# A diagonal LSTM on one core: x + h of the narrow steps formed by an accumulating DMA

## The diff under test

The blocks 0 to 4 and 27 to 30 of each chain (18 in all) are no longer added by VectorE. GpSimd, when the block's last h is written, issues a DMA that reads h_out and adds it to x_raw on the chip; the block's store waits for that DMA. h_out has two places, taken in turn by the blocks added in this way, and VectorE waits, ahead of the first h of a block, for the DMA that last read the place. A block that is added step by step uses place 0 and waits for both blocks before it, which concerns block 5 and block 31. Block 31 is now added step by step. To make room, the float32 identity lies in the weights' input buffer and is written after the weights' transposes.

```diff
--- before.py
+++ after.py
@@ -145,15 +145,20 @@
     return i, bounds[i], bounds[i + 1] - bounds[i]
 
 
-def one_add(k):
+def by_dma(k):
 
     t0, n, _, _ = BLOCKS[k]
-    return small(t0) and small(t0 + n - 1)
+    return small(t0) and small(t0 + n - 1) and k + 1 < NBLK
+
+
+def dma_adds_to(k):
+
+    return sum(by_dma(j) for j in range(k % XBUF, k + 1, XBUF))
 
 
 def adds_to(k):
 
-    return sum(1 if one_add(j) else BLOCKS[j][1] for j in range(k + 1))
+    return sum(BLOCKS[j][1] for j in range(k + 1) if not by_dma(j))
 
 
 def diagonal_lstm_program(nc, x, x_diag, w_all, b_is, b_ss, ident16, group_mean, out_diag):
@@ -186,7 +191,7 @@
         stats = sb("stats", [P, 2, CHUNKS, 6], F32)
         half = sb("half", [P, B], F32)
         early_sigmoid = sb("early_sigmoid", [P, 1], F32)
-        ident32 = sb("ident32", [P, P], F32)
+        ident32 = w_nat[:, 0, 0, :]
         minus_shift = sb("minus_shift", [P, len(SCALAR_STATS)], F32)
         squares = sb("squares", [P, len(SCALAR_STATS), HALVES], F32)
         power2 = sb("power2", [P, len(SCALAR_STATS), 2], F32)
@@ -202,7 +207,7 @@
 
         h_hi = sb("h_hi", [P, CH + 1, (H + 2) * B], F16)
         h_lo = sb("h_lo", [P, CH + 1, (H + 2) * B], F16)
-        h_out = sb("h_out", [P, CH, Q * SLOT + B], F32)
+        h_out = sb("h_out", [P, CH, 2, Q * SLOT + B], F32)
         cell_g = sb("cell_g", [P, CH + 1, 2, B * (H + 1)], F32)
         fio = sb("fio", [P, CH, 3, B * H], F32)
 
@@ -236,6 +241,7 @@
         s_norm_act = [sem(f"x_normalised_by_scalar_{c}") for c in range(CH)]
         s_xhi = [sem(f"x_hi_ready_{c}") for c in range(CH)]
         s_xlo = [sem(f"x_lo_ready_{c}") for c in range(CH)]
+        s_added = [[sem(f"out_added_by_dma_{c}_{j}") for j in range(XBUF)] for c in range(CH)]
         s_out = [sem(f"out_added_{c}") for c in range(CH)]
         s_pre = [sem(f"gate_sum_{g}") for g in "figo"]
         s_fig = sem("gates_f_i_g")
@@ -275,9 +281,9 @@
         def h_columns(c, t, n):
 
             k, _ = place(t)
-            if one_add(k):
-                return step_columns(h_out[:, c], t, n)
-            return h_out[:, c, 0:n]
+            if by_dma(k):
+                return step_columns(h_out[:, c, k % 2], t, n)
+            return h_out[:, c, 0, 0:n]
 
         block = ctx.enter_context(nc.Block())
 
@@ -300,7 +306,10 @@
                 sp.dma_start(x_raw[:, c, j, 0:n], x_diag[c, :, OFFSET[k]:OFFSET[k + 1]]).then_inc(s_x[c][j], 16)
 
             def store(c, k):
-                sp.wait_ge(s_out[c], adds_to(k))
+                if by_dma(k):
+                    sp.wait_ge(s_added[c][x_buffer(c, k)], 16 * dma_adds_to(k))
+                else:
+                    sp.wait_ge(s_out[c], adds_to(k))
                 size = OFFSET[k + 1] - OFFSET[k]
                 sp.dma_start(out_diag[c, :, OFFSET[k]:OFFSET[k + 1]],
                              x_raw[:, c, x_buffer(c, k), 0:size]).then_inc(s_store[c][x_buffer(c, k)], 16)
@@ -491,6 +500,11 @@
                     last = nc.vector.tensor_tensor(coming_state(h_hi, t), spread(o[:, n - 1:n]),
                                                    spread(tanh[:, n - 1:n]), ALU.mult)
                 last.then_inc(s_hhi, 1)
+                k, i = place(t)
+                if i == 0:
+                    for j in (k - 2, k - 1):
+                        if j >= 0 and by_dma(j) and (j % 2 == k % 2 or not by_dma(k)):
+                            dve.wait_ge(s_added[c][x_buffer(c, j)], 16 * dma_adds_to(j))
                 nc.vector.tensor_tensor(h_columns(c, t, n), o, tanh, ALU.mult).then_inc(s_h, 1)
 
             def h_low(u, c, t):
@@ -504,17 +518,10 @@
                 last.then_inc(s_hlo, 1)
 
             def add_x(c, t):
-                k, i = place(t)
-                t0, n, _, _ = BLOCKS[k]
-                here = x_raw[:, c, x_buffer(c, k)]
-                if not one_add(k):
-                    m = pixels(t)
-                    out, h = step_columns(here, t, m), h_columns(c, t, m)
-                elif i + 1 == n:
-                    size = OFFSET[k + 1] - OFFSET[k]
-                    out, h = here[:, 0:size], h_out[:, c, 0:size]
-                else:
+                k, _ = place(t)
+                if by_dma(k):
                     return
+                out, h = step_columns(x_raw[:, c, x_buffer(c, k)], t, pixels(t)), h_columns(c, t, pixels(t))
                 nc.vector.tensor_tensor(out, out, h, ALU.add).then_inc(s_out[c], 1)
                 added[c] += 1
 
@@ -558,7 +565,7 @@
                     normalise_first(c, k + 1, *share)
                 elif u < LEAD:
                     late_chunks(1)
-                if u > 0 and UNITS[u - 1][0] == c:
+                if u > 0 and UNITS[u - 1][0] == c and added[c]:
                     dve.wait_ge(s_out[c], added[c])
                 h_high(u, c, t)
                 if u > 0:
@@ -689,9 +696,8 @@
             nc.scalar.activation(w_split[:, 0], w_nat[:], ACT.Identity, scale=up[:, 0:1])
             nc.scalar.activation(w_nat[:], w_nat[:], ACT.Identity, scale=up[:, 0:1]).then_inc(s_whi, 1)
             wt = w_t[:].rearrange("p l g s i -> p (l g s i)")
-            act.wait_ge(s_consts, 32)
-            nc.scalar.copy(ident32[:], ident[:]).then_inc(s_ident, 1)
             act.wait_ge(s_wtrans, 1)
+            nc.scalar.copy(ident32, ident[:]).then_inc(s_ident, 1)
             for n in range(3):
                 nc.scalar.copy(wt[:, 1024 * n:1024 * n + 1024], banks[0][n][:].bitcast(F16))
             nc.scalar.copy(bias_t[:].rearrange("p g i -> p (g i)"),
@@ -737,8 +743,20 @@
             nc.gpsimd.tensor_tensor(w_split[:, 1].rearrange("p g s i -> p (g s i)"),
                                     w_nat[:].rearrange("p g s i -> p (g s i)"),
                                     w_split[:, 0].rearrange("p g s i -> p (g s i)"), ALU.subtract).then_inc(s_wsplit, 1)
+            def add_block(u, c, k):
+
+                size = OFFSET[k + 1] - OFFSET[k]
+                pool.wait_ge(s_h, u + 1)
+                nc.gpsimd.dma_start(x_raw[:, c, x_buffer(c, k), 0:size], h_out[:, c, k % 2, 0:size],
+                                    accum_op=ALU.add).then_inc(s_added[c][x_buffer(c, k)], 16)
+
             start(0)
-            start(1)
+            for u, (c, t) in enumerate(UNITS):
+                if (c, t) == (1, 0):
+                    start(1)
+                k, i = place(t)
+                if by_dma(k) and i + 1 == BLOCKS[k][1]:
+                    add_block(u, c, k)
 
         @block.tensor
         def _(pe):
@@ -770,7 +788,7 @@
                     pe.wait_ge(s_act_moments, number - 2)
                 if part % (CHUNKS // PIECES) == 0:
                     pe.wait_ge(s_stage[m % STAGES][part // (CHUNKS // PIECES)], 16 * (m // STAGES + 1))
-                last = nc.tensor.matmul(banks[1][number % 3][:, 0:SUB], ident32[:], image_ap(m, part * SUB, SUB),
+                last = nc.tensor.matmul(banks[1][number % 3][:, 0:SUB], ident32, image_ap(m, part * SUB, SUB),
                                         start=part == 0, stop=part + 1 == CHUNKS)
                 if part + 1 == CHUNKS:
                     last.then_inc(s_columns, 1)
```

## What the kernel has to compute

```python
i_s = einsum('oi,bihw->bohw', w_is, skew(group_norm(x))) + b_is    # row r shifted right by r: 127 columns
def step(h, c, i_s_t):                                             # one column, 64 rows
    h_shift = h moved down by one row
    gates = i_s_t + w_ss[..., 0] @ h_shift + w_ss[..., 1] @ h + b_ss
    o, f, i = sigmoid(...); g = tanh(...)
    c = f * c + i * g
    h = o * tanh(c)
out = x + unskew(all h)
```

## Baseline

| what | value |
|---|---|
| median of three runs | 1155.44 us |
| the profiled execution: its time / its span | 1154.16 / 1152.3 us |
| busy, whole span | PE 1088.0, VectorE 946.4, ScalarE 731.8, GpSimd 13.7 us |
| 110 to 130 us (20 us): busy PE / VectorE | 18.19 / 16.78 us |
| 130 to 150 us (20 us): busy PE / VectorE | 19.29 / 18.24 us |
| 150 to 200 us (50 us): busy PE / VectorE | 48.86 / 45.51 us |
| 300 to 900 us (600 us): busy PE / VectorE | 597.38 / 483.23 us |
| 1080 to 1120 us (40 us): busy PE / VectorE | 39.36 / 34.30 us |
| 1120 to 1152 us (32 us): busy PE / VectorE | 25.10 / 23.17 us |
| L518, the add of h to x, all 196 | 98.2 us busy, mean 501 ns |

### Its profile

One profiled execution on the slowest core, in us unless ns is written; L12 is line 12 of the kernel. 1 busy time (PEld: TensorE's weight loads), 2 busy tenths in 40 slices (PEclk: granted clock), 3 DMA queues, 4 the chain that ended last, 5 costly groups with the idle time before them and its releaser, 6 DMA issues.

```text
span 1152.3 us, 23467 instructions
## 1 busy us (share of the span) xinstructions
PE 1088.0 (94%) x9548; PEld 752.6 (65%) x9548; DVE 946.4 (82%) x2336; ACT 731.8 (64%) x1417; POOL 13.7 (1%) x13
## 2 busy tenths in 40 slices
PE   1497999999999999999999999999999999999997
PEld 1155889988776655555444444555566677899996
DVE  8786999999888887886886868787887877888887
ACT  2275677877776665655565556565666777788654
POOL 3000000000000000000000000000000000000000
PEclk9698999999999999999999999999999999999998
DMA  9985121222211312113012021203021022121110
GB/s 361 408 328 177 55 86 66 74 84 92 102 49 63 119 58 81 51 67 138 1 69 105 32 94 40 96 29 115 1 106 72 26 87 79 58 72 52 44 57 30
DMA packets 28475, 107.18 MB, mean 93 GB/s; under 512 B 4048, under 2 KB 6736, under 8 KB 27344
## 3 DMA queue, kind: packets, MB, share of 16 engines
q1 hardware_dynamic: 28368, 105.69, 25.1%
HBM read 70.06 MB, written 35.62 MB: 92 GB/s over the span
## 4 chain that ended last, share of the span: by engine, by line
PE 74%; DVE 15%; issue 6%; ACT 3%; DMA 2%; SPq 0%; POOLq 0%; POOL 0%; DVEq 0%
PE gate L842 33%; PE gate L828 24%; PE gate L846 8%; PE gate L848 8%; DVE fio L476 2%; DVE h_hi L489 2%; DVE x_lo L450 2%; DVE stats L357 2%; DVE cell_g L478 2%; ACT cell_g L631 2%; DVE h_lo L500 1%; DVE h_out L494 1%; DMA stage<-in_x 1%; DVE x_raw L518 1%; DVE x_norm L445 1%
## 5 line engine op out<-in xcount | busy, mean ns | idle before, releaser
L842 PE MATMUL gate<-h_hi,w_t 128*128 128x384 f16 (+60 forms) x4032 | 548.9, 275 | 6.5 <-DVE h_hi L491 2.6
L618 ACT ACTIVATE fio<-gate,bias,down 128x392 f32<-128x392 f32 (+59 forms) x510 | 306.1, 634 | 230.8 <-PE gate L848 228.5
L842 PEld LDWEIGHTS gate<-h_hi,w_t 128*128 128x128 f16 x4032 | 322.3, 98 | 146.1 <-DVE h_hi L489 6.3
L828 PE MATMUL gate<-x_hi,w_t 128*128 128x8 f16 (+54 forms) x2032 | 357.8, 274 | 0.0
L828 PE MATMUL gate<-x_lo,w_t 128*128 128x8 f16 (+54 forms) x1016 | 267.6, 274 | 0.0
L476 DVE TENSOR_TENSOR fio<-fio,cell_g 128x752 f32<-128x752 f32 (+61 forms) x254 | 176.1, 693 | 106.6 <-ACT cell_g L618 95.2
L846 PE MATMUL gate<-h_lo,w_t 128*128 128x384 f16 (+60 forms) x1008 | 243.5, 275 | 3.9 <-DVE h_lo L500 2.6
L848 PE MATMUL gate<-h_lo,w_t 128*128 128x384 f16 (+60 forms) x1008 | 243.2, 275 | 0.0
L828 PEld LDWEIGHTS gate<-x_hi,w_t 128*128 128x128 f16 x2032 | 177.1, 98 | 70.5 <-issue 3.6
L489 DVE TENSOR_TENSOR h_hi<-fio,cell_g 128x376 f16<-128x376 f32 (+61 forms) x254 | 108.8, 428 | 69.1 <-ACT cell_g L631 63.5
L631 ACT ACTIVATE cell_g<-cell_g 128x376 f32<-128x376 f32 (+61 forms) x254 | 105.7, 416 | 84.9 <-DVE cell_g L478 84.0
(11 more groups left out here) (78 smaller groups left out, 443.9 us busy)
## 6 DMA issues: line engine op xcount, KB each, us to landing
stage<-in_x SPq DMA_DIRECT2D x48, 512.0 KB, 12.3
x_raw<-in_x SPq DMA_DIRECT2D x16, 512.0 KB, 15.3
x_raw<-in_x_diag SPq DMA_DIRECT2D x4, 1024.0 KB, 4.8
out_diag<-x_raw SPq DMA_DIRECT2D x4, 1024.0 KB, 4.2
x_raw<-in_x_diag SPq DMA_DIRECT2D x4, 960.0 KB, 4.5
out_diag<-x_raw SPq DMA_DIRECT2D x4, 960.0 KB, 3.7
x_raw<-in_x_diag SPq DMA_DIRECT2D x4, 896.0 KB, 4.4
out_diag<-x_raw SPq DMA_DIRECT2D x4, 896.0 KB, 4.2
```

Source lines behind the costliest of these rows:

```text
L618: last = nc.scalar.activation(out, banks[c][g][:, 0:n], func, bias=bias[:, g:g + 1], scale=down[:, 0:1])
L828: last = nc.tensor.matmul(out[g][:, 0:m], w_t[:, l, g, IS, :], moving, start=not small(t) and number == 0, stop=t == 0 and number == 2, sk ...
L842: nc.tensor.matmul(out[g], w_t[:, l, g, part, :], h_hi[:, c, a + shift:a + shift + n], start=False, stop=False, skip_group_check=True)
```

## Measured

About level: a run takes 0.19% less time than it did.

The changed kernel takes 1153.03 us (median of 19 runs, 1151.5 to 1154.11), the kernel before 1155.03 us (19 runs, 1153.13 to 1157.68). The ratio is 0.9981, 95% interval 0.9975 to 0.9988: faster by 2.2 us (1.4 to 2.9); the medians differ by 2.0 us. The profiled execution has a span of 1150.5 us, for 1152.3 us before.

A forecast was written before the change was run, and what follows sets the result against it. TensorE was taken as the limit over most of the span, with the change acting at both ends, late on through VectorE. The terms -3.6 +0.5 +1.8 +0.4 -1.3 sum to -2.2 us: 1153.2 us, range 1150.5 to 1158.5 us.

The forecast's parts named there:

- the adds in the end: From about 1094 us, adds of blocks 27 to 30 lie in VectorE's chain of waits, 4.3 us; 3.6 us comes back.
- the wait ahead of block 5: Ahead of block 5 the gap is about 5 us; waiting for the accumulating DMA costs perhaps 0.4 us in all.
- its chances: Whole kernel: faster by over 0.2% 0.44, within 0.2% 0.27, slower by over 0.2% 0.29.
- Block 31's small adds: At block 31, two whole-block adds give way to eight small ones, costing about +0.5 us.
- The wait ahead of block 31: Before block 31, a DMA of estimated 4 us against 2.1 us available stalls VectorE about 1.8 us, once.
- The removed adds at the start: Between 70 and 165 us some 5 us of VectorE is freed; TensorE's little idle time limits the gain to 1.3 us.
- The strongest way to the other side: Accumulating DMA of 8 to 10 us: waits ahead of blocks 31 and 5 cost 6 and about 5 us; near 1161 us.

## Review

### Why the prediction was right, and where its terms were off

**Main cause of the measured outcome.** The block adds left VectorE, and at both ends of the kernel the chain of waits runs largely through VectorE: 48% of it from 121 to 205 us (TensorE 30%) and 76% from 1095 us on, but 6% between. That gave back 4.35 us, 1.54 us at the start (read from 121 us on) and 2.81 us in the end. The change then lost 2.8 us of it again in two waits of VectorE for the accumulating DMA, ahead of blocks 5 and 31 of chain 0. VectorE stands idle 1.31 us and 1.37 us there, and this costs 1.37 us and 1.45 us. The measured gain is 2.2 us (ratio 0.9981, 0.9975 to 0.9988). With the waits alone taken away, by letting the step-by-step blocks write h to the other place, the kernel took 1149.95 us, ratio 0.9959 (0.9947 to 0.9972). With neither adds, DMAs nor waits in the 18 blocks it took 1149.96 us, so the DMAs cost nothing beyond the two waits.

These figures are leads. A unit is one step of one chain (254 in all, in the same order in every kernel), and the lead of a kernel at a unit is how much earlier than the kernel before it starts to write that unit's h_out.

**The sum and the direction held.** Forecast were 1153.2 us and a gain of 2.2 us; 1153.03 us was measured. In the traces, from the point where the images are loaded, the gain is 0.17 + 1.38 = 1.55 us; the difference of the profiled spans is 1.8 us. That the sum came out so close is partly luck. Two terms were too favourable, by 0.8 us (the adds in the end) and 1.0 us (the wait ahead of block 5); three were too cautious, by 0.5, 0.35 and 0.2 us. The forecast also started from the 1155.44 us of three runs, where 19 runs give 1155.03 us. And its chances don't go with its sum: a gain of 2.2 us is 0.19%, within 0.2%, which was given 0.27, less than the 0.44 for a larger gain; measured was 0.19% (0.12 to 0.25%).

**What the block adds give back in the end: 3.6 us forecast, 2.8 us measured.** It was said that the adds of blocks 27 to 30 are 4.3 us of the chain of waits and that most comes back. By the lead at each unit, with the same gains in the kernel without the waits, the two adds of 0.74 us gave back 0.80 us together, those of 0.60 us 0.95 us, those of 0.47 us 0.69 us, and those of 0.33 us 0.41 us (this last read with the waits away). Each later add gives back 0.12 to 0.13 us less than its time in the chain. The reason is seen in two rows of VectorE's timeline. h_lo reads h_out, and in the changed kernel, with nothing between them, it starts 0.22 us after it:

```profile
1137.34 0.19 DVE L508 TENSOR_TENSOR h_out<-fio,cell_g 128x40 f32<-128x40 f32 x1
1137.56 0.20 DVE L514 TENSOR_TENSOR h_lo<-h_out,h_hi 128x40 f16<-128x40 f32 x1
```

The kernel before, at the same unit, has the other chain's block add in that gap, and h_lo starts 0.45 us after h_out. So an add of 128x256, 0.42 us long and 0.34 us to the next start, lengthens the unit by 0.23 us only (0.20 us by the lead):

```profile
1140.09 0.19 DVE L494 TENSOR_TENSOR h_out<-fio,cell_g 128x40 f32<-128x40 f32 x1
1140.20 0.42 DVE L518 TENSOR_TENSOR x_raw<-x_raw,h_out 128x256 f32<-128x256 f32 x1
1140.54 0.19 DVE L500 TENSOR_TENSOR h_lo<-h_out,h_hi 128x40 f16<-128x40 f32 x1
```

For block 27 the adds' return is smaller still (0.31 and 0.49 us of 0.74 us). The chain of waits is still TensorE's up to 1096 us in the changed kernel, which would explain the lower return of the first; no run separates it.

**Block 31's small adds: +0.5 us forecast, 0 measured.** They fall wholly into the same gap. With an add of 128x32 between them, h_lo starts 0.22 us after h_out, as without:

```profile
1141.17 0.18 DVE L508 TENSOR_TENSOR h_out<-fio,cell_g 128x32 f32<-128x32 f32 x1
1141.28 0.19 DVE L525 TENSOR_TENSOR x_raw<-x_raw,h_out 128x32 f32<-128x32 f32 x1
1141.39 0.19 DVE L514 TENSOR_TENSOR h_lo<-h_out,h_hi 128x32 f16<-128x32 f32 x1
```

From its second unit on the lead stays at 1.70 to 1.71 us through all of block 31. The span ends 1.8 us earlier, so what follows the last h_out, where the two whole-block adds stood, brings 0.1 us.

**The wait ahead of block 31: 1.8 us forecast, 1.45 us measured.** The mechanism is the one named: chain 0's first h of block 31 waits for the DMA that reads block 30's h, and chain 1's wait runs in its shadow. From the end of the last h_out to the next it took 3.7 us, of which 0.28 us pass until GpSimd starts and 3.31 us from there to landing; 4 us were estimated. The time that VectorE had anyway between the two was 2.3 us, for 2.1 us. (4 less 2.1 is 1.9, not the 1.8 of the sum.) GpSimd's own instruction is 0.86 us of it (timeline of GpSimd, changed kernel):

```profile
1136.59 0.86 POOL L750 DMA_DIRECT2D x_raw<-h_out  x1 [9.08 <-DVE h_out L508]
```

The Trainium skill, DMA: Bandwidth & Descriptors, section "Latency and other measured facts", gives about 1 us for the first byte of a DMA whose descriptors GpSimd writes; the 0.86 us of the instruction is near it, though no row here shows the first byte.

**The wait ahead of block 5: 0.4 us forecast, 1.37 us measured. This is the step that failed.** It was said that the gap between block 4's last h and block 5's first is about 5 us, and that the wait costs perhaps 0.4 us in all. Both sides of it were off. The gap was counted from the start of that last h; from its end, with the adds gone, it is 4.1 us. And from there to the next h it took 5.5 us, of which the DMA, of 320 KB, is 5.09 us; 4 us were estimated. (4 us within a gap of 5 us would have been no wait at all; the 0.4 us was an allowance.) The chain of waits:

```profile
141.52 0.24 DVE h_out L508
141.76 0.28 issue
142.04 5.09 DMA x_raw<-h_out
147.13 0.03 issue
147.16 0.02 DVEq L507
147.18 0.04 issue
147.22 0.33 DVE h_out L508
```

Why this DMA was slow isn't settled. A load of 320 KB by the SP queue is in flight beside it, from 141.80 to 144.88 us; chain 1's DMA of the same size, at 199.28 us with no other transfer in flight, took 3.56 us. But one of 128 KB took 4.59 us at 135.46 us, also with nothing beside it.

Nor does TensorE take the wait up later, though it is busy 19.29 of 20 us there in the kernel before: with the waits alone taken away the kernel came to 1081 us with 1.37 us more of a lead gained since 121 us, for 1.31 us of idle time. Up to 205 us VectorE has the largest part of the chain of waits (48%), and this stall of it reached the end; from 205 to 1090 us TensorE has 92% of that chain.

**The removed adds at the start: 1.3 us forecast, 1.54 us measured** (the waits taken away, 121 to 1081 us). The adds took 5.4 us of VectorE time, 4.2 us of it after 121 us; what those before it gave can't be read. With blocks 0 to 4 added by VectorE again, the kernel neither gained nor lost there (0.08 us). By the lead, four of the seven adds after 121 us gave back 0.34 to 0.49 us each, of 0.55 to 0.82 us. The other three brought nothing that lasts: chain 1's of blocks 0 and 1 (0.25 and 0.42 us), and its add of block 4, where the lead rises by 0.60 us at unit 49 and is back to within 0.1 us of its old value at unit 52, where TensorE takes over.

**The strongest way to the other side** was a DMA of 8 to 10 us. The longest of the 18 took 7.3 us to land, during the image loads, where nothing waits for it; the two that are waited for took 5.09 and 3.31 us. (The costs named for it, 6 and 5 us, would make 1162 us with the other terms, not 1161.)

### What to carry to other kernels

Work that is moved off the engine that sets the pace must be followed to the next wait on it: here, of 4.35 us that the removed adds gave, 2.8 us were lost again in two waits for the buffer that the DMA still read, and writing the step-by-step blocks to the other buffer gives them back. An instruction placed between a write and the instruction that reads it costs less than its duration, as it fills a gap that is there anyway (here 0.12 us for instructions of 0.2 us). And a busy share of 96% doesn't show that an engine alone sets the time: what a microsecond is worth is seen by how the lead over the other trace changes unit by unit.

### What the runs showed of the hardware

- An accumulating DMA within the chip's SBUF, issued by GpSimd, took 2.3 to 7.3 us from issue to landing (median 3.3 us, 48 to 320 KB), and its instruction on GpSimd 0.86 us, once 0.92 and once 1.05 us, with no relation to the size. Plain transfers of 128 to 320 KB in the kernel before took 1.9 to 3.1 us (60 to 150 us).
- The same DMA of 128 KB at the same place took 3.31, 3.56 and 4.03 us in the executions of three kernels (the changed one, the one without the waits, the one with DMAs for blocks 27 to 30 alone).
- Neither the transfers nor the issues slowed VectorE: with the DMAs and without them its largest group has a mean of 694 ns, the 170 instructions that a DMA overlaps after 121 us take 49.82 and 49.86 us, and the gains from 121 us on agree to 0.01 us.
- On VectorE two instructions of 0.19 us start 0.10 to 0.12 us apart where the second doesn't need the first, and 0.22 us apart where it reads its result.
